# A four-block image kernel rebuilt: scan per four images, group sums from additions, packed block 3, norms of blocks 1 and 2 on ScalarE

### What is the reference?

```python
def group_norm(x):            # per image, 32 groups of 3 channels over all 256 pixels
    m = mean(x, group); v = var(x, group)
    return (x - m) / sqrt(v + 1e-5)

# block 0: a linear recurrence of 16 states along rows and along columns, both ways, and a gate
def ssm1d(x, A, Win, Wg, Wout, Wskip):              # x: n lines of 16 pixels, 96 channels
    gu = sigmoid(x @ Wg.T + bg) * (x @ Win.T + bin)
    h = scan(lambda h, gu_t: h @ A + gu_t, gu)      # 16 steps
    return h @ Wout.T + bout + x @ Wskip.T + bskip
v = group_norm(x)
y = 0.25 * (rows both ways + columns both ways)     # four ssm1d of v
h1 = gelu(layer_norm_over_channels(v) @ g1.T + g1_b)
g = sigmoid(h1 @ g2.T + g2_b)
x = x + g * y + (1 - g) * v
# block 1: the largest of 0 and (v rolled by +-2 rows or columns) - v, then a product and GELU
v = group_norm(x)
x = x + gelu(batch_norm(w1 @ v + w2 @ max_j))
# block 2: depthwise 11 x 11 convolution whose kernels are sums of four bumps
v = group_norm(x)
x = x + depthwise(v, bumps * weights)
# block 3: 96 x 96 product, filter in the spectrum of 8 x 8 patches, depthwise 3 x 3,
# GELU of one half times the other, product 48 -> 96
v = group_norm(x)
t = dw3x3(ifft(fft(w_in @ v) * filter))
x = x + w_out @ (gelu(t[:48]) * t[48:])
```

### What was edited?

The 13 steps are replaced by one list of calls for each engine, all eight pairs written out, with tiles in two buffers and with PSUM banks that change their use from call to call (a table names the bank of every use and the events that free it). `xs` holds all eight pairs from the start and is added to in place. The parts:

- The scan of block 0 takes four images (two pairs): one set of weights, 64 moving columns where there were 32, and its inputs and states go by DMA once for each four images. The product of the states and that of `v` are one product of 128 rows.
- The group sums of blocks 1 to 3 come from the additions of the residual (`accum_out` of the VectorE addition) and from a ScalarE square with `accum_out`, in place of `bn_stats`; each pair and each block has its own chain.
- The normalised tiles of blocks 1 and 2 are made by ScalarE, as that of block 3 was.
- The two residual additions that GpSimd made (blocks 0 and 1) are made by VectorE; GpSimd keeps the roots, `x + v` of block 0, half of the weighing, and copies of border rows that let the maxima of block 1 be taken in six operations without wrap.
- Block 3 of pairs 0 and 4 has no 3 x 3 convolution of its own: its channels ride in partitions that were empty, 16 channels each in the tiles of the three pairs that follow. All nine taps are made on VectorE (before: two on ScalarE, their sum on GpSimd, seven on VectorE).

```diff
-            def scan(k):
-                pe.wait_ge(s["seq_loaded"], 32 * (j + 1))
...
-                            if m == 0:
-                                dst = p_toep[:, mo * LN:(mo + 1) * LN]
...
-                            last = mm(dst, lhs, seq[:, m, ci, :], start=ci == 0, stop=ci == 1)
+            def scan(q):
+                pe.wait_ge(s[f"seq_in{q}"], 64)
+                freed(pe, "scan", q)
...
+                            moving = seq[q % 2][:, m, :, ci, :]
+                            last = mm(dst, toep[:, m, ci, mo * 128:(mo + 1) * 128], moving, start=ci == 0, stop=ci == 1)
...
-                mm(p_d[0:C, :], dlhs[C:128, :], v_hs[C:128, :], start=False, stop=True).then_inc(s["d_done"], 1)
-                mm(p_d[0:C, :], dlhs[0:C, :], v0, start=True, stop=False).then_inc(s["d_from_v_done"], 1)
+                mm(own("change0", p)[0:C, :], w("dlhs"), pix(vh[q], a), start=True, stop=True).then_inc(s["change0_done"], 1)
...
+            def means(b, p):
+                pe.wait_ge(s[f"add{b}_done"], p + 1)
+                pe.wait_ge(s[f"squares{b}_done"], p + 1)
+                freed(pe, f"means{b + 1}", p)
+                mm(own(f"means{b + 1}", p)[0:C, 0:4], w("group768", 0, C), sums[:, b, p, :], start=True, stop=True
+                   ).then_inc(s[f"means{b + 1}_done"], 1)
...
+            def squares(b, p):
+                for i in range(NP):
+                    last = f(squared[:, b, i * PIX:(i + 1) * PIX], xs[:, image(p, i)], ACT.Square, accum_out=sums[:, b, p, 2 + i:3 + i])
...
+            def normalise1(p):
+                act.wait_ge(s["shift1_done"], p + 1)
+                for i in range(NP):
+                    last = f(bare(p)[:, i, :], xs[:, image(p, i)], ACT.Identity, bias=shift[:, 0, p, i:i + 1],
+                             scale=rstd[:, 0, p, i:i + 1])
...
-            def normalise(st):
-                for i in range(NP):
-                    at = slice(i * PIX, (i + 1) * PIX)
-                    last = ts(vs[st][:, at], xs[st][:, at], moments[:, 0, st, i:i + 1], rstd[:, st, i:i + 1],
-                              ALU.subtract, ALU.mult)
...
+            def factors(b, p):
+                pool.wait_ge(s[f"var{b + 1}_done"], p + 1)
+                tt(rstd[:, b, p, :], var[:, b, p, :], w("mhalf", 0, C)[:, 0:2], ALU.pow).then_inc(s[f"rstd{b + 1}_done"], 1)
+                pool.wait_ge(s[f"rstd{b + 1}_done"], p + 1)
+                tt(shift[:, b, p, :], mean[:, b, p, :], rstd[:, b, p, :], ALU.mult).then_inc(s[f"shift{b + 1}_done"], 1)
...
-                tt(x2[:, :], x1[:, :], gelu1[:, :], ALU.add).then_inc(s["x2_done"], 1)
+            def add1(p):
+                dve.wait_ge(s["gelu1_done"], p + 1)
+                for i in range(NP):
+                    last = stt(xs[:, image(p, i)], gelu1[p % 2][:, i * PIX:(i + 1) * PIX], 1.0, xs[:, image(p, i)],
+                               ALU.mult, ALU.add, accum_out=sums[:, 1, p, i:i + 1])
...
-                f(x3_late[:, :], x3[:, :], ACT.Copy).then_inc(s["x3_late_done"], 1)
-                f(x2_late[:, :], x2[:, :], ACT.Copy).then_inc(s["x2_late_done"], 1)
-                f(x3_later[:, :], x3_late[:, :], ACT.Copy).then_inc(s["x3_later_done"], 1)
-                f(tap_a[:, :, :], tpad[:, 0:ROWS, 0:W], ACT.Copy, scale=taps[:, 0:1])
-                f(tap_b[:, :, :], tpad[:, 0:ROWS, 1:1 + W], ACT.Copy, scale=taps[:, 1:2]
...
+            def gap_product(g, u):
+                pe.wait_ge(s["prod_done"], 3 * g + u + 1)
+                last = mm(own("gap", g)[0:C, :], w("wgap")[:, u * C:(u + 1) * C], prod[u][:, :],
+                          start=u == 0, stop=u == 2)
...
+            def taps(p, third):
+                for t in range(3 * third, 3 * third + 3):
+                    src = tpad[j % 2][:, t // 3:t // 3 + ROWS, t % 3:t % 3 + W]
+                    if t == 0:
+                        last = ts(acc, src, weights[:, 0:1], None, ALU.mult)
+                    else:
+                        dve.wait_ge(s["tap_steps"], 9 * j + t)
+                        last = stt(acc, src, weights[:, t:t + 1], acc, ALU.mult, ALU.add)
```

More of the change, by code:

```diff
@@ L119, in shape_constants @@
     return c
+BANK = {
+    "means0": (3, 7, 3, 6,),
+    "filter": (4,),
+    "proj": (5, 2, 0, 0,),
+    "ln": (6, 5, 4, 0,),
+    "h1": (0, 3, 7, 1,),
+    "scan": (1, 2, 7, 0,),
+    "gate": (7, 3, 4, 1, 4, 7, 0, 5,),
[5 rows of a table added]
+    "conv": (5, 1, 2, 1, 6, 0, 0, 1,),
+    "back": (3, 4, 7, 5, 7, 5, 4, 3,),
+    "means3": (7, 7, 7, 1, 3, 7, 0, 2,),
+    "mix": (6, 5, 3, 5, 2, 3, 4, 4,),
+    "spectrum": (0, 2, 2, 1, 7, 5, 7, 3,),
+    "inverse": (4, 4, 5, 2, 1, 7,),
+    "gap": (6, 6,),
+    "out": (4, 0, 5, 0, 1, 2,),
+}
@@ L122, in build @@
+"""
 def build(nc, x, wts, out):
@@ L126, in build @@
     AX = mybir.AxisListType
-    cols, NW = weight_layout()
+    cols, ends = weight_layout()
+    NW = ends[-1]
     ctx = ExitStack()
@@ L165, in build @@
[L165 to L174, removed]
@@ L187, in build @@
-        gelu3, prod3 = sb("gelu3", [CP, N]), sb("prod3", [CP, N])
+        xs = sb("xs", [C, PAIRS * N])
+        vh = [sb(f"vh{q}", [128, 2 * N]) for q in range(QUADS)]
+        stats = sb("stats", [C, B, 2, 3])
+        sq0 = sb("sq0", [C, B, 2])
+        mom0 = sb("mom0", [C, 2, B])
+        msq0, var0, rstd0 = (sb(n, [C, B]) for n in ("msq0", "var0", "rstd0"))
+        neg0, shift0, rstd0p1 = (sb(n, [C, B]) for n in ("neg0", "shift0", "rstd0p1"))
+        sums = sb("sums", [C, 3, PAIRS, 4])
@@ L230, in after @@
-        def after(eng, name, count):
[L233 to L241, removed]
+        rinv = sb("rinv", [128, NPT])
+        axd, axa, ax = (sb(n, [128, NPT, W]) for n in ("axd", "axa", "ax"))
@@ L247, in _ @@
         def _(sp):
[L248 to L257, removed]
@@ L292, in _, with load_x, load_weights @@
-            for k in range(FILL):
-                step(k, k)
-            with sp.Fori(FILL, PAIRS - 1) as k:
-                step(k, FILL)
-            for k in range(PAIRS - 1, STEPS):
-                step(k, k)
+            def load_x(q):
+                sp.dma_start(xs[:, 2 * q * N:2 * (q + 1) * N], x[:, 2 * q * N:2 * (q + 1) * N]).then_inc(s[f"x_in{q}"], 16)
+            def load_weights(k):
+                a, b = (0, *ends)[k], ends[k]
+                sp.dma_start(wt[:, a:b], wts[:, a:b]).then_inc(s[f"w_in{k}"], 16)
@@ new lines, in toeplitz_lines @@
+            def toeplitz_lines():
+                sp.wait_ge(s["strip_done"], 1)
+                for m in range(2):
+                    for half in range(2):
+                        first = strip[m * S:(m + 1) * S, :, :]
+                        rows = bass.AP(tensor=first.tensor, offset=first.offset + (15 - half) * S,
+                                       ap=[list(first.ap[0]), [-2 * S, 8], [1, 256]])
+                        sp.dma_start(lines[:, m, half, :], rows).then_inc(s["lines_in"], 16)
@@ new lines, in convolve @@
+            def convolve(p, co):
+                if co == 0:
+                    if p == 0:
+                        pe.wait_ge(s["bumps_done"], 1)
+                    pe.wait_ge(s["xw_dve"], p + 1)
+                    pe.wait_ge(s["xw_pool"], p + 1)
+                    freed(pe, "conv", p)
+                for j, (n, ci) in enumerate([(n, ci) for n in range(NPT) for ci in range(2)]):
+                    r = P8 * (1 + co - ci)
+                    last = mm(own("conv", p)[:, co * NP * C:(co + 1) * NP * C],
+                              bumps[:, n, r:r + P8, :].rearrange("p a b -> p (a b)"),
+                              xw[p % 2][:, n, ci, :, :].rearrange("p a b -> p (a b)"), start=j == 0, stop=j == 2 * NPT - 1)
+                if co == 1:
+                    last.then_inc(s["conv_done"], 1)
@@ L559, in _, with to_spectrum @@
-            for k in range(FILL):
-                step(k, k)
-            with pe.Fori(FILL, PAIRS) as k:
-                step(k, FILL)
-            for k in range(PAIRS, STEPS):
-                last_step(k)
+                last.then_inc(s["mix_done"], 1)
+            def to_spectrum(p):
+                pe.wait_ge(s["t_pix_done"], p + 1)
+                freed(pe, "spectrum", p)
+                mm(own("spectrum", p)[:, 0:2 * NP * C], w("dft"), t_pix[p % 2][:, :, :].rearrange("p a b -> p (a b)"),
+                   start=True, stop=True).then_inc(s["spectrum_done"], 1)
@@ new lines, in _ @@
+            norm_bias()
+            more_powers(2)
+            project(0)
+            more_powers(4)
+            project(1)
+            layer_norm_products(0)
+            more_powers(8)
+            layer_norm_products(1)
+            first_means(1)
+            mean_squares(0)
+            mean_squares(1)
+            first_means(2)
+            project(2)
+            layer_norm_products(2)
+            project(3)
+            layer_norm_products(3)
+            transpose_h1(0)
+            scan(0)
@@ new lines, in _ @@
+            gate_product(0)
+            gate_product(1)
+            first_means(3)
```

(245 more changed lines are left out.)

1985 lines of the change are left out of this document (1014 added, 971 removed), and 5 rows, old and new, of the table BANK.

### What does the profiler show before the change?

How to read it: one execution, slowest core, us unless ns; L and a number is a source line. 1 busy time by engine, 2 the same in 40 slices (tenths; PEclk the granted TensorE clock), 3 DMA queues, 4 the chain that set the end, 5 groups by cost and what they waited for, 6 DMA issues and landing times. The chain is left out here.

```text
span 304.5 us, 3400 instructions
## 1 busy us (share of the span) xinstructions
PE 236.7 (78%) x964; PEld 161.4 (53%) x964; DVE 187.8 (62%) x467; ACT 123.1 (40%) x219; POOL 105.1 (35%) x121
## 2 busy tenths in 40 slices
PE   0678769687989899979897969899985798871812
PEld 0445256256367478638844864578555567660500
DVE  1619445148234943675787667646947967888462
ACT  1232532343244444337345643374360634444320
POOL 2310250254054364225623552256216443413010
PEclk9999999955559957987778877677796959997555
DMA  5051001001001001000100010000000000000000
GB/s 188 0 73 36 4 4 40 1 0 34 10 3 32 12 0 18 24 4 0 34 11 28 0 37 9 26 0 9 9 26 0 1 28 0 27 2 26 1 26 26
DMA packets 8288, 6.14 MB, mean 20 GB/s; under 512 B 6096, under 2 KB 6608, under 8 KB 8144
## 3 DMA queue, kind: packets, MB, share of 16 engines
q1 hardware_dynamic: 8272, 5.95, 8.2%
HBM read 2.80 MB, written 1.57 MB: 14 GB/s over the span
## 5 line engine op out<-in xcount | busy, mean ns | idle before, releaser
L553 PE MATMUL bank<-xw,bumps 128*128 128x192 f32 x256 | 62.9, 416 | 0.0
L553 PEld LDWEIGHTS bank<-xw,bumps 128*128 128x128 f32 x256 | 58.2, 253 | 8.0 <-issue 7.2
L1103 DVE SCALAR_TENSOR_TENSOR conv<-tpad,weights,conv 112x528 f32<-112x528 f32 x48 | 36.7, 764 | 1.0
L961 DVE BATCH_NORM_STATS2 stats<-x 96x6 f32<-96x256 f32 x64 | 23.3, 411 | 17.4 <-POOL x L900 11.3
L882 POOL TENSOR_TENSOR xw<-x_pix,weights 128x384 f32<-128x384 f32 x16 | 18.6, 1179 | 32.8 <-ACT x_pix L669 32.8
L892 POOL TENSOR_TENSOR x<-x,gelu 96x512 f32<-96x512 f32 x8 | 10.3, 1283 | 55.0 <-ACT x_late L713 40.6
L838 POOL TENSOR_TENSOR rstd<-gvar,weights 96x2 f32<-96x2 f32 (+2 forms) x19 | 24.4, 1284 | 2.7 <-DVE gvar L984 2.1
L978 DVE TENSOR_REDUCE moments<-bank 96x4 f32<-96x8 f32 (+2 forms) x19 | 3.2, 167 | 29.3 <-PE bank L309 29.3
L706 ACT ACTIVATE gelu<-bank,bn 96x512 f32<-96x512 f32 x8 | 6.2, 774 | 37.2 <-PE bank L437 37.2
L655 ACT ACTIVATE v<-x,shift,rstd 96x256 f32<-96x256 f32 x16 | 8.7, 593 | 28.5 <-POOL shift L842 28.5
L421 PEld LDWEIGHTS bank<-seq,toep 128*128 128x128 f32 x128 | 19.9, 245 | 0.6 <-DMA seq<-gu_row 0.4
(11 more groups left out here) (135 smaller groups left out, 463.7 us busy)
## 6 DMA issues: line engine op xcount, KB each, us to landing
x<-x_channels SPq DMA_DIRECT2D x8, 192.0 KB, 2.7
out_channels<-x_out SPq DMA_DIRECT2D x8, 192.0 KB, 2.1
weights<-weights_packed SPq DMA_DIRECT2D x1, 1202.5 KB, 5.5
lines<-strip SPq DMA_DIRECT2D x4, 128.0 KB, 4.1
seq<-gu_col SPq DMA_DIRECT2D x8, 32.0 KB, 2.1
seq<-gu_row SPq DMA_DIRECT2D x8, 32.0 KB, 2.1
hs_row<-hs SPq DMA_DIRECT2D x8, 32.0 KB, 2.1
v_hs<-hs SPq DMA_DIRECT2D x16, 16.0 KB, 1.9
```

Source lines behind the costliest of these rows:

```text
L553: last = mm(p_conv[:, co * NP * C:(co + 1) * NP * C], bumps[:, n, q:q + P8, :].rearrange("p a b -> p (a b)"), xw[:, n, ci, :, :].rearrange ...
L961: last = nc.vector.bn_stats(stats[:, st, i, :], xs[st][:, i * PIX:(i + 1) * PIX])
L1103: stt(conv[:, :, :], src, taps[:, t:t + 1], so_far[:, :, :], ALU.mult, ALU.add).then_inc(s["tap_done"], 1)
```

### How long did it take before?

| what | value |
|---|---|
| median of 3 runs | 320.58 us (312.49 to 321.51) |
| the profiled execution's own time | 306.37 us |
| its span | 304.5 us |
| busy: TensorE / VectorE / ScalarE / GpSimd | 236.7 / 187.8 / 123.1 / 105.1 us |
| mean granted TensorE clock | 0.80 of full speed |

### What was expected?

The prediction took TensorE to bound the kernel: 30 us less work leaves about 206 us busy, plus about 50 us of waits gives a 256 us span, about 260 us timed, range 238 to 290.

### What happened to the run time?

Faster: a run takes 26.4% less time than it did.

The changed kernel takes 229.16 us (median of 10, 226.67 to 232.86) where the kernel before took 321.27 us in the same comparison (median of 10, 308.68 to 323.27): a ratio of 0.736, with a 95% interval of 0.729 to 0.744. The ratio is taken over fast runs alone, and most runs of the kernel before were slower ones, so it is not the quotient of the two medians (0.713). Either way the changed kernel is faster by more than a quarter. The profiled execution took 228.84 us, its span is 227.1 us, against 306.37 us and 304.5 us before.

The account below looks back on a forecast made before the run.

Parts of the forecast that it names:

- TensorE bounds the kernel: Whole kernel before: TensorE busy 236.7 of 304.5 us, in the middle 22.3 of 25 us at clock 0.80.
- 30 us of TensorE's work go: Merged product, scan, group products, transposes of h1 and inverse transforms: 30 us less on the path, leaving about 206.
- the one merged product: Block 0, states and `v`: two products of 14.8 and 11.8 us become one of about 13.
- Waits shrink from 68 to about 50 us: TensorE's waits: two buffers, free banks and one chain per pair shorten them; start and last pair's nine taps stay serial.
- most of the 68 us lay at the two ends: TensorE's waits before, mostly at start and end: in the last 29 us it works 10.2, one pair alone in block 3.
- 256 us of span, about 260 us timed: Whole kernel: 206 us busy plus 50 us of waits; timed runs exceed the span by 2 us or more.
- ScalarE ends near 135 us busy, VectorE below 180: Busy times of the other engines after the change; neither was to overtake TensorE on average.
- the squares and norms: Added to ScalarE: 32 normalising and 48 squaring operations at about 593 ns, 47 us.
- the two taps: Two taps of block 3's nine that leave ScalarE; listed among its losses without a size of their own.
- the two reorderings: Two reorderings that leave ScalarE; listed beside three copies of x (15 us), without a size of their own.
- The strongest way to the other side: Engine queues: calls not ready block engines, ScalarE's longer queue delays norms; waits 110 us, about 325 us; slower given 0.07.

### Why the prediction missed

The prediction had the right direction and the right engine, and it lay 31 us too high: 260 us, range 238 to 290, against 229.16 us measured.

The main cause of the gain is that TensorE, whose work sets most of the time before and after, is done 77.4 us sooner, from 304.5 to 227.1 us of span. Counting its busy time times its clock as work at full speed, and the rest of the busy time as lost to the clock, that is 25.2 us less work, 25.4 us less lost at the half clock, 1.2 GHz for 2.4 (68.1 to 42.7 us), and 26.8 us less waiting. That its work is on the path was shown by putting two pieces of it back (the scan in twice as many products of half the columns, and the products of states and of `v` apart): 24 us slower, with the other engines unchanged. That it is not mainly VectorE's relief was shown by putting 48 statistics operations back on VectorE, 14.6 us more of busy time in the trace: 8.9 us slower by the medians, 5.7 us by the spans.

Step by step:

- TensorE bounds the kernel. This held; it is busy 186.1 of 227.1 us after. From 150 to 200 us VectorE is fuller, busy for 22.8 to 22.9 of each 25 us, which the prediction did not see.
- 30 us of TensorE's work go and leave about 206 us busy. This is the step that failed most: 186.1 us were left. The products that the change touches were sized almost rightly: their groups fell from 102.1 to 67.5 us, 35 us where 30 were forecast (the one merged product took 10.6 us where 13 was forecast, the scan 12.8 where 12 was). That the scan came so near is partly luck: its work was halved, but three of its four runs fell into the half clock, where five of eight had run at the full clock before. The other 15 us of the miss are in the work that stayed, which the prediction carried over at its old price: 148.5 us before, 133.2 after. The convolution of block 2, with not one instruction changed, went from 62.9 to 45.9 us; it ran at the full clock (2.4 GHz; the granted clock is 1.00 from 102 to 198 us) where before it had run partly at half (1.2 GHz; 0.80 from 100 to 125 us). The prediction quoted the 0.80 and then gave the clock no term. That the clock is a lever was shown from both sides: filling one 3.3 us wait of the changed kernel with useless products made it 7.3 us faster, with 8.9 us less lost to the half clock, and filling waits of the kernel before with 22 us of useless products, counted at full speed, left it no slower (309.1 against 313.3 us).
- Waits shrink from 68 to about 50 us. Right in kind, too small: 41.0 us were left, a miss of 9 us. Putting five of the doubled tiles back to one buffer raised the waits by 7.5 us, with work and clock nearly the same; the rest of the 27 us wasn't taken apart. That most of the 68 us lay at the two ends was misread: the first 25 and the last 29.5 us held 32 of them.
- 256 us of span, about 260 us timed. The changed kernel's time is 2 us above its span, not 4: another 2 us. 20 + 9 + 2 are the 31 us.
- ScalarE ends near 135 us busy, VectorE below 180, and neither overtakes TensorE on average. ScalarE ended at 108.2 us and VectorE at 146.9 us. It was oversized for ScalarE, without effect on the forecast time: the squares and norms added about what was forecast, but the two taps (11.6 us) and the two reorderings (17.2 us) that leave it already bring the prediction's own sum to about 126 us, and more left it than was listed.
- The norms of blocks 1 and 2 on ScalarE, which the change's name singles out, are a small part: made by GpSimd instead, with nothing else changed, the kernel took 235.9 us, 6.7 us more. Left on VectorE they were not run.
- The strongest way to the other side, a fixed order of calls that doesn't fit the true durations, with waits of 110 us and 325 us in all, didn't come about; its own terms, 206 and 110 us, give 316 us of span, some 320 us timed.

Three things stay open. The medians lie 92 us apart and the two traces account for 77.4 of them. The clock is shown to be a lever, but what in the change keeps it at full from 102 to 198 us was not isolated. And the clock's part depends on where its falls lie, which an edit elsewhere can move: with the norms moved to GpSimd, about 4 of the 6.1 us that the span rose were clock.

### What carries over to other kernels?

Price the work that a change leaves alone as well as the work that it removes: where the granted clock of a stretch is below 1, ask whether the change will raise it, and give that a term of its own, up to half of the busy time that runs at 0.50. In this kernel, bound by TensorE, a microsecond of its work at full speed cost about 1.5 us of time when it was put back (24 us for 15.5). Before reading a clock column, check it against two equal products, one early and one late.

### What did the runs show of the hardware?

- The clock column reads 1.00 at the start of every trace here while products take the half-clock time (in the changed kernel a projection 2.07 us at 14 us, 1.02 us at 55 us). In these traces it fits the durations only from the first recorded change on.
- The half clock nearly doubles small products too, not only wide ones: 16 products of 17 columns took 1.86 us at full and 3.44 us at half.
- Products of 32 moving columns took as long as products of 64, with 128 x 128 weights. 16 of 32 columns in the kernel before took 3.46 us at the half clock and 1.87 us at the full one; 16 of 64 columns took 3.51 us at half in the changed kernel, and 1.89 us at full in the one with its wait filled. So the scan's work was halved, and its busy time fell only from 19.9 to 12.8 us: five of the eight scans of the kernel before ran at the full clock, and three of the four of the changed kernel at half.
- TensorE's clock stood at half for 28 us in which the profile shows the engine busy without a gap (70 to 98 us of the changed kernel), with products of one column and of 17 columns among those of 512, and it rose again with the convolutions, whose products fill 128 x 128. The Trainium skill, page "TensorE: Matmul & The Clock Gate", Part 1, names the full rate beside a busy engine; in this stretch the trace differs (28.00 of 28.00 us busy at 0.50), and the measurement decides. Why the clock stayed down there was not isolated.
